# Moving the passes of a first layer norm between search groups, and writing a key table with two DMA queues

### What does this kernel compute?

```python
h = jnp.maximum(_layernorm(x), 0.0)                       # first normalization
aggr = segment_sum(h[src] + edge_attr, dst)               # over the edges
x = x + (1.0 + eps) * h + relu(aggr @ W1 + b1) @ W2 + b2
h = jnp.maximum(_layernorm(x), 0.0)
q, k, v = (h[src] @ qW), (h[dst] @ kW), (h[dst] @ vW)     # 4 heads of 24
s = exp(clip(sum(q * k), -10, 10))                        # per edge and head
w = s / (segment_sum(s, src)[src] + 1e-08)
x = x + h + segment_sum(w * v, src)
```

### What does the change do?

Six of the seven VectorE passes change their place, and ScalarE's square with them. The sum for the mean follows search group 1 (counted from 0), the centring follows group 2, the sum of the squares follows group 3. The normalization itself comes right behind the search, the test for sorted `dst` behind that, then the rest of h against its first fp16 part, then the sum of x and (1 + eps) h; the flag comes after all of these. The windows are written by two DMAs, 55 partitions from SyncE's queue and 55 from ScalarE's, the second behind the two loads of x; GpSimd waits for both.

```diff
@@ -203,7 +203,8 @@
             sp.wait_ge(key_ready, 1)
             ids = srct[:, :]
             windows = bass.AP(ids.tensor, ids.offset, [ids.ap[0], [BS, EB], [1, P]])
-            sp.dma_start(keys_d.rearrange("(p b) c -> p b c", b=EB), windows).then_inc(keys_out, 16)
+            keys_3 = keys_d.rearrange("(p b) c -> p b c", b=EB)
+            sp.dma_start(keys_3[0:EP // 2], windows[0:EP // 2]).then_inc(keys_out, 16)
             sp.wait_ge(pad_out, 16)
             sp.wait_ge(frow_ready, 1)
             sp.dma_start(first_d[0:WB * P].rearrange("(b p) -> b p", p=P), frow[:, :]).then_inc(frow_out, 16)
@@ -228,6 +229,11 @@
             act.dma_start(xn[:, 0:NT - 1, :],
                           x[0:(NT - 1) * P, :].rearrange("(t p) f -> p t f", p=P)).then_inc(x_in, 16)
             act.dma_start(xn[0:TAIL, NT - 1, :], x[(NT - 1) * P:N, :]).then_inc(x_in, 16)
+            act.wait_ge(key_ready, 1)
+            ids = srct[:, :]
+            windows = bass.AP(ids.tensor, ids.offset, [ids.ap[0], [BS, EB], [1, P]])
+            keys_3 = keys_d.rearrange("(p b) c -> p b c", b=EB)
+            act.dma_start(keys_3[EP // 2:EP], windows[EP // 2:EP]).then_inc(keys_out, 16)
             act.wait_ge(xc_ready, 1)
             act.activation(sq[:, :, :], xc[:, :, :], ACT.Square).then_inc(sq_ready, 1)
             act.wait_ge(var_ready, 1)
@@ -259,7 +265,7 @@
             pool.memset(vb[:, :, :, DH:DH + 1], 1.0).then_inc(pool_done, 1)
             pool.wait_ge(past_ready, 1)
             pool.wait_ge(first_ready, 1)
-            pool.wait_ge(keys_out, 16)
+            pool.wait_ge(keys_out, 32)
             for b in range(WB):
                 pool.indirect_dma_start(
                     out=krow[:, b, :], out_offset=None, in_=keys_d,
@@ -324,6 +330,8 @@
             dve.tensor_tensor(srct[:, :], srct[:, :], dstt[:, :], ALU.bitwise_or).then_inc(key_ready, 1)
             dve.nop().then_inc(dstf_ready, 1)
 
+            LN_AT = 1
+            assert LN_AT + 2 < len(rgroups)
             for g, blocks in enumerate(rgroups):
                 dve.wait_ge(rowp_ready, g + 1)
                 n = len(blocks)
@@ -333,22 +341,40 @@
                 link(dve.tensor_tensor(less[:, blocks, :], rows[:, :, 0:EB],
                                        thr[:, blocks].unsqueeze(2).to_broadcast([P, n, EB]), ALU.is_lt))
                 dve.tensor_reduce(first_c[:, blocks], less[:, blocks, :], axis=AX.X, op=ALU.add).then_inc(rowp_used, 1)
+                if g == LN_AT:
+                    dve.wait_ge(x_in, 32)
+                    link(dve.tensor_reduce(mean[:, :], xn[:, :, :], axis=AX.X, op=ALU.add))
+                    link(dve.tensor_scalar(mean[:, :], mean[:, :], 1.0 / D, None, ALU.mult))
+                elif g == LN_AT + 1:
+                    dve.tensor_tensor(xc[:, :, :], xn[:, :, :], mean[:, :].unsqueeze(2).to_broadcast([P, NT, D]),
+                                      ALU.subtract).then_inc(xc_ready, 1)
+                elif g == LN_AT + 2:
+                    dve.wait_ge(sq_ready, 1)
+                    link(dve.tensor_reduce(rstd[:, :], sq[:, :, :], axis=AX.X, op=ALU.add))
+                    dve.tensor_scalar(rstd[:, :], rstd[:, :], 1.0 / D, LN_EPS, ALU.mult, ALU.add).then_inc(var_ready, 1)
             dve.wait_ge(rowp_used, len(rgroups))
             link(dve.scalar_tensor_tensor(out=first[:, :], in0=cnt[:, :], scalar=float(EB), in1=first_c[:, :],
                                           op0=ALU.mult, op1=ALU.add))
             link(dve.tensor_scalar(first_c[:, :], first[:, :], float(NB - 1), None, ALU.min))
             dve.tensor_copy(first_i[:, :], first_c[:, :]).then_inc(first_ready, 1)
+            dve.wait_ge(turnp_ready, 1)
+            dve.tensor_copy(frow[:, :], turnp[0:WB, 0:P]).then_inc(frow_ready, 1)
+
+            dve.wait_ge(eps_in, 16)
+            link(dve.tensor_scalar(eps1[:, :], eps1[:, :], 1.0, None, ALU.add))
+            dve.wait_ge(std_ready, 1)
+            link(dve.reciprocal(rstd[:, :], rstd[:, :]))
+            link(dve.scalar_tensor_tensor(out=sq[:, :, :], in0=xc[:, :, :], scalar=0.0,
+                                          in1=rstd[:, :].unsqueeze(2).to_broadcast([P, NT, D]),
+                                          op0=ALU.max, op1=ALU.mult))
+            dve.nop().then_inc(h_ready, 1)
             unsorted = less[0:EP, :, :].rearrange("p a b -> p (a b)")[:, 0:EC]
             link(dve.tensor_tensor(unsorted, dstf[:, 0:EC], dstf[:, 1:EC + 1], ALU.is_gt))
             dve.tensor_reduce(bad[:, :], unsorted, axis=AX.X, op=ALU.add).then_inc(bad_ready, 1)
-            dve.wait_ge(turnp_ready, 1)
-            dve.tensor_copy(frow[:, :], turnp[0:WB, 0:P]).then_inc(frow_ready, 1)
-
-            dve.wait_ge(x_in, 32)
-            link(dve.tensor_reduce(mean[:, :], xn[:, :, :], axis=AX.X, op=ALU.add))
-            link(dve.tensor_scalar(mean[:, :], mean[:, :], 1.0 / D, None, ALU.mult))
-            dve.tensor_tensor(xc[:, :, :], xn[:, :, :], mean[:, :].unsqueeze(2).to_broadcast([P, NT, D]),
-                              ALU.subtract).then_inc(xc_ready, 1)
+            dve.wait_ge(part_ready, 1)
+            dve.tensor_tensor(xc[:, :, :], sq[:, :, :], hpart[:, :, 0, :], ALU.subtract).then_inc(rest_ready, 1)
+            dve.scalar_tensor_tensor(out=xn[:, :, :], in0=sq[:, :, :], scalar=eps1[:, 0:1], in1=xn[:, :, :],
+                                     op0=ALU.mult, op1=ALU.add).then_inc(xe_ready, 1)
 
             dve.wait_ge(fback_in, 32)
             link(dve.tensor_tensor(fnext[:, :], fnext[:, :], frow[:, :], ALU.subtract))
@@ -364,22 +390,6 @@
             link(dve.tensor_tensor(fl[:, 4:5], fl[:, 2:3], fl[:, 3:4], ALU.mult))
             link(dve.tensor_tensor(fl[:, 5:6], fl[:, 4:5], fl[:, 1:2], ALU.mult))
             link(dve.tensor_copy(flag_i[:, :], fl[:, 5:6]))
-
-            dve.wait_ge(sq_ready, 1)
-            link(dve.tensor_reduce(rstd[:, :], sq[:, :, :], axis=AX.X, op=ALU.add))
-            dve.tensor_scalar(rstd[:, :], rstd[:, :], 1.0 / D, LN_EPS, ALU.mult, ALU.add).then_inc(var_ready, 1)
-            dve.wait_ge(eps_in, 16)
-            link(dve.tensor_scalar(eps1[:, :], eps1[:, :], 1.0, None, ALU.add))
-            dve.wait_ge(std_ready, 1)
-            link(dve.reciprocal(rstd[:, :], rstd[:, :]))
-            link(dve.scalar_tensor_tensor(out=sq[:, :, :], in0=xc[:, :, :], scalar=0.0,
-                                          in1=rstd[:, :].unsqueeze(2).to_broadcast([P, NT, D]),
-                                          op0=ALU.max, op1=ALU.mult))
-            dve.nop().then_inc(h_ready, 1)
-            dve.scalar_tensor_tensor(out=xn[:, :, :], in0=sq[:, :, :], scalar=eps1[:, 0:1], in1=xn[:, :, :],
-                                     op0=ALU.mult, op1=ALU.add).then_inc(xe_ready, 1)
-            dve.wait_ge(part_ready, 1)
-            dve.tensor_tensor(xc[:, :, :], sq[:, :, :], hpart[:, :, 0, :], ALU.subtract).then_inc(rest_ready, 1)
 
             def convert(g):
                 n = len(groups[g])
```

### What did one profiled run look like?

How to read it: one execution, slowest core, us unless ns; L and a number is a source line. 1 busy time by engine, 2 the same in 40 slices (tenths; PEclk the granted TensorE clock), 3 DMA queues, 4 the chain that set the end, 5 groups by cost and what they waited for, 6 DMA issues and landing times. The chain is left out here.

```text
span 3075.1 us, 72581 instructions
## 1 busy us (share of the span) xinstructions
PE 2228.7 (72%) x23141; PEld 1057.2 (34%) x23141; DVE 2639.9 (86%) x3641; ACT 2328.4 (76%) x3592; POOL 1601.5 (52%) x941
## 2 busy tenths in 40 slices
PE   4388888888888866666666666666666666666666
PEld 3277777777777741111111111111111111111111
DVE  5776777777777749999999999999999999999998
ACT  0376777777777758888878887888888888888887
POOL 1411011111111117777777777777777777777776
PEclk9999999999999979999999999999999999999999
DMA  5587788777777843333333333333333332333332
GB/s 160 143 287 262 268 274 275 268 267 266 274 266 269 277 152 84 88 87 88 87 86 87 88 87 84 89 85 89 85 88 92 82 90 85 90 88 87 86 88 56
DMA packets 318176, 449.80 MB, mean 146 GB/s; under 512 B 118228, under 2 KB 279580, under 8 KB 317942
## 3 DMA queue, kind: packets, MB, share of 16 engines
q1 hardware_dynamic: 258239, 282.06, 32.3%
q10 hardware_dynamic: 58903, 163.27, 14.5%
q0 software_dynamic: 800, 1.64, 0.2%
HBM read 268.78 MB, written 178.07 MB: 145 GB/s over the span
## 5 line engine op out<-in xcount | busy, mean ns | idle before, releaser
L1273 POOL TENSOR_TENSOR wa<-wa,counts 128x968 f32<-128x968 f32 (+1 forms) x637 | 1425.7, 2238 | 498.9 <-ACT wa L1253 498.9
L1187 PE MATMUL sca<-qb,kb 32*128 32x484 f32 (+1 forms) x2548 | 696.5, 623 | 615.7 <-DVE wa L1321 598.6
L1290 DVE SCALAR_TENSOR_TENSOR wb<-scb,counts 128x968 f32<-128x968 f32 (+1 forms) x637 | 741.1, 1163 | 56.0 <-issue 5.8
L1321 DVE TENSOR_SCALAR wa<-sca 128x968 f32<-128x968 f32 (+1 forms) x637 | 734.4, 1153 | 0.0
L1249 ACT ACTIVATE scb<-scb 128x968 f32<-128x968 f32 (+1 forms) x637 | 611.1, 959 | 154.6 <-DVE scb L1316 154.6
L1187 PE MATMUL scb<-qb,kb 32*128 32x484 f32 (+1 forms) x2548 | 696.5, 623 | 0.0
L1253 ACT ACTIVATE wa<-wa 128x968 f32<-128x968 f32 (+1 forms) x637 | 642.0, 1008 | 26.3
L1200 PE MATMUL acc<-wb,vb 128*32 128x484 f32 (+1 forms) x2548 | 645.5, 585 | 2.5 <-POOL wa L1273 2.5
L1200 PE MATMUL acc<-wa,vb 128*32 128x484 f32 (+1 forms) x2548 | 645.5, 585 | 0.0
L1187 PEld LDWEIGHTS sca<-qb,kb 32*128 32x128 f32 x2548 | 193.1, 185 | 1162.7 <-DVE wa L1321 1129.7
L931 ACT ACTIVATE slab<-grp 128x392 f16<-128x392 f32 x784 | 379.9, 498 | 230.2 <-PE grp L1035 164.3
(11 more groups left out here) (158 smaller groups left out, 1925.8 us busy)
## 6 DMA issues: line engine op xcount, KB each, us to landing
count_d<-rowsT ACTq DMA_DIRECT2D x294, 512.0 KB, 3.6
counts<-count_d SPq DMA_DIRECT2D x588, 242.0 KB, 2.6
attr_w<-in_edge_attr SPq DMA_DIRECT2D x392, 240.0 KB, 3.9
counts<-count_d SPq DMA_DIRECT2D x49, 232.0 KB, 2.6
keys_d<-srct SPq DMA_DIRECT2D x1, 6875.0 KB
dst_w<-dstf_d SPq DMA_DIRECT2D x196, 5.0 KB, 4.2
count_d<-rowsT ACTq DMA_DIRECT2D x49, 64.0 KB, 3.3
q_d<-qt SPq DMA_DIRECT2D x49, 64.0 KB, 3.5
```

Of the source, the lines that this page charges most:

```text
L1187: last = pe.matmul(bank, kb[32 * q:32 * q + 32, t * P:(t + 1) * P], qb[32 * q:32 * q + 32, par, 0:wd], start=True, stop=True)
L1273: pool.tensor_tensor(wa[:, r, :, 0:wd], wa[:, r, :, 0:wd], cnt[:, t % C, 0:wd].unsqueeze(1).to_broadcast([P, 2, wd]), ALU.mult).then_inc(w ...
L1290: dve.scalar_tensor_tensor(out=wb[:, ring(t), :, 0:wd], in0=scb[:, (par + t) % 2, :, 0:wd], scalar=REST_LO, in1=cnt[:, t % C, 0:wd].unsque ...
L1321: dve.tensor_scalar(wa[:, r, :, 0:wd], sca[:, :, 0:wd], CLIP, -CLIP, ALU.min, ALU.max).then_inc(clip_a, 1)
```

### What were the times without the change?

| what | before |
|---|---|
| median of three runs | 3078.36 us |
| the profiled execution: time, span of the trace | 3077.09 us, 3075.1 us |
| TensorE, VectorE, ScalarE, GpSimd busy in the span | 72%, 86%, 76%, 52% |
| key windows: issued at, gathers begin at | 22.3 us, 70.6 us |
| the 25 gathers: first and last begin at | 70.6 us, 117.5 us |
| first instruction of the graph stage that counts as busy | 124.5 us |

### Faster or slower?

The edit hardly moved the run time (-0.47%).

After the change the kernel takes 3064.14 us, the median of six runs (3061.12 to 3067.63), against 3078.06 us of six runs before (3075.55 to 3082.26): 13.9 us less, a ratio of 0.9953 with a 95% interval of 0.9941 to 0.9966. The profiled execution took 3063.55 us, with a span of 3061.5 us.

The account below looks back on a forecast made before the run. The prediction took the prelude's end to hang on the gathers, which wait for the key windows. It summed 8 + 3 - 1 = 10 us saved, carried through unchanged, to 3068 us, range 3061 to 3074.

Parts of the forecast that it names:

- where the prelude's end hangs: Prelude, first 124.5 us: its end hangs on the gathers, the conversions wait for the last; a gain carries through unchanged.
- the search pays almost nothing: Search in the prelude: three passes fill VectorE's idle 4.3 us before each group; search ends 1 to 2 us later, near 54 us.
- a pass with two large operands costs a gather about 4 us: Gathers in the prelude: 4.73 us beside such a pass instead of 1.25 us; four such passes, about 4 us lost at each.
- the landing of the windows: Write of the key windows in the prelude: two queues shorten it, landing near 62 us instead of about 70 us.
- the forecast 10 us: Whole change, in the prelude: 8 + 3 - 1 = 10 us saved, carried through unchanged.
- 8 us for the moved passes: Gathers in the prelude: with windows landing at 70 us as before, only two passes hold up gathers, 8 us saved.
- 3 us for the two queues: Gathers in the prelude: of 8 us earlier landing only about 3 kept, since earlier gathers meet passes again until 75 us.
- 1 us lost: Prelude: the 1 us subtracted in the sum 8 + 3 - 1 = 10 us, given without a source.

### Why was the prediction right, and where its sum was off?

**The main cause.** The kernel became 13.9 us faster because the key windows land 12.9 us earlier, at 57.7 us instead of 70.6 us, once two DMA queues write them at the same time, and because the moved passes keep the earlier gathers from meeting more VectorE work. Neither part does it alone. With the two queues alone the first gather began at 58.0 us, but the gathers stretched over 51.8 us instead of 46.8 us, and the graph stage began 7.5 us earlier. With the moved passes alone it began 5.9 us earlier. Together it was 12.8 us, a little less than the 13.4 us of the two gains added.

**Right: where the prelude's end hangs.** The prediction said that the gathers set the end of the prelude, and that a shift of them would be carried through. In all eight profiled kernels the graph stage began 7.1 to 7.2 us after the last gather began, wherever that lay between 96.9 and 117.5 us.

**Right: the search pays almost nothing.** Three passes between the search groups were forecast to delay the search by 1 to 2 us; it ended 0.9 us later, still ahead of the windows, and 0.5 us of that was there already when the windows were issued. TensorE's two PSUM buffers and VectorE's idle 4.3 us before each group took up the rest.

**Right: a pass with two large operands costs a gather about 4 us.** The prediction read this from a gather of 4.73 us beside such a pass. With two such passes left out of the changed kernel the graph stage began 7.7 us earlier, at 104.06 us instead of 111.74 us, and the gathers beside them fell from 4.7 to 0.94 us. Both stores, of h and of the sum, were moving beside them in that run, so they are not the cause.

**Off: the landing of the windows.** The prediction put it near 62 us; it was 57.7 us. The estimate went by the middle of the single write, where the DMA engines were 0.70 busy, and left out how slow its end was: the share sank to 0.51 between 54 and 64 us and 0.28 between 64 and 74 us. The semaphore on which the gathers wait was raised by eleven completions of that write, between 54.1 and 69.7 us, and by 22 of the two halves, between 53.7 and 56.8 us. The earliest part of the write ended at about the same time in both; what the two queues took away is the lag of the others. By 62 us the changed kernel had begun two gathers that a landing at 62 us would have put off, at 1.25 us each an estimate of 2.5 us, and that is most of the way from the forecast 10 us to the measured 12.8 us at the graph stage.

**Off: the split into 8 us for the moved passes, 3 us for the two queues and 1 us lost.** The 8 us rested on windows that land at 70 us as before. With the moved passes alone they landed at 76.5 us, because the normalization is done earlier and the store of h, issued at 60.5 us, then runs into the write of the windows. With that store issued at 69.8 us instead, the windows landed at 71.0 us again and the graph stage began 7.1 us earlier than before the change, close to the 8 us. So the two queues, added to the moved passes, were worth 6.9 us at the graph stage (118.64 to 111.74 us) and not 3 us: they also finish the write before the store of h begins. The 1 us, for which the prediction gives no source, was not lost: a later search costs nothing while the first gather waits for the windows, and that gather began at 57.7 us with the search's result there since 53.8 us. One share of the sum was too large and the other too small; that the sum came within 3 us of the measured 12.8 us is in part luck.

**Why two queues write faster, as far as it is settled.** It is not the cut into halves. The same two halves on one queue landed at 75.5 us, with 155 GB/s between 34 and 44 us, well before the store of h, where two queues show 238 GB/s. Nor is one queue slow as such: with a cut of 96 and 14 partitions a single queue moved 271 GB/s at a share of 0.98 between 34 and 44 us. The single write of 110 partitions kept the 16 DMA engines 0.66 to 0.74 busy between 24 and 54 us, and its eleven completions lay up to 15.6 us apart. The Trainium skill's page "DMA: Bandwidth & Descriptors" (section "Why a DMA increments its semaphore by 16 and not by 1") states that a DMA runs on the largest number of engines up to 16 that divides its partitions. By that rule 110 partitions use 11 of 16 engines, halves of 55 use 11 each, and 96 and 14 use 16 and 14. The traces agree: they show 11, 22 and 30 completions, and for 110 and 96 partitions shares of 0.74 and 0.98 between 34 and 44 us. Two halves at once showed 0.79. Why their completions fall within 3.1 us, and how the two queues share the engines, was not tried and stays open.

### What carries over to other kernels?

When a chain of transfers hangs on one large write, look at the DMA share through the whole write: here 0.70 in the middle and a long thin end showed that the write left DMA engines idle and that its completions lay far apart, and a second queue was worth more than the rate in the middle suggested. On the kernel before, a cut into 96 and 14 partitions on one queue filled the engines at first, but in the one run that was made it brought only 3.2 us at the graph stage, as its small second part came late. Before a long VectorE pass is moved, check what GpSimd and the DMA queues do at its old and its new place: here a gather issued beside a pass with two large operands waited for its end, and a store that it released earlier ran into a transfer that something else was waiting for. Run each part of a change alone before its share is told: here the shares at the graph stage nearly add up (7.5 and 5.9 us, 12.8 us together), though the moved passes alone made the windows land 5.8 us later.

### What did the runs show of the hardware that was not expected?

A gather that a VectorE pass with two operands in SBUF held ended about 0.8 us after the pass, whatever the pass computed (1.0 us where it was the first of the 25). In the changed kernel the pass that began at 86.25 us ended at 91.29 us (86.25 + 5.04), and the gather beside it at 92.10 us (86.38 + 5.72); the one at 66.12 us ended 0.82 us after its pass. TENSOR_TENSOR and SCALAR_TENSOR_TENSOR did this here; TENSOR_REDUCE did not. With the two queues alone, the gathers beside the reduction at 72.22 us took 0.94 to 0.95 us each. The Trainium skill's page "SBUF — State Buffer" (section "Who interferes with whom") states that a VectorE instruction with two SBUF inputs contends with a GpSimd instruction that reads SBUF, and that a reduction never does. These runs agree with both; the gather reads its indices `first_i`.

Two queues were worth more than the time to issue. The single write of 110 partitions was issued in 1.03 us and landed 12.9 us later than the two halves. The Trainium skill's page "DMA: Bandwidth & Descriptors" (section "Issuing engines are not separate DMA queues") states that starting DMAs on several engines at once "will only save the time on the sequencer it takes to initiate the DMA". The measurement decides here, since an issue of 1.03 us leaves no room for a gain of 12.9 us. The same two DMAs of 55 partitions showed 155 GB/s on one queue and 238 GB/s on two between 34 and 44 us. Part of that difference may be the issue: on one queue the second half took 23.68 us to issue.
